# Two 64-row tiles for keys and values in a streaming cross-attention kernel

**Profile.** How to read it: one execution, slowest core, us unless ns; L and a number is a source line. 1 busy time by engine, 2 the same in 40 slices (tenths; PEclk the granted TensorE clock), 3 DMA queues, 4 the chain that set the end, 5 groups by cost and what they waited for, 6 DMA issues and landing times.

```text
span 329.4 us, 14778 instructions
## 1 busy us (share of the span) xinstructions
PE 318.8 (97%) x6281; PEld 259.1 (79%) x6284; DVE 146.5 (44%) x292; ACT 251.8 (76%) x321; POOL 66.0 (20%) x73
## 2 busy tenths in 40 slices
PE   8899999999999999999999999999999999989894
PEld 3678888888888888888888888888888888757462
DVE  7531484835535334445254262344442444434671
ACT  5688888888888888888888888888888888841130
POOL 7421212212121211212121211212121211002000
PEclk9999999999999999999999999999999999999999
DMA  6567745537454373373454543633723744109300
GB/s 184 160 191 234 240 170 175 199 103 255 142 210 138 100 257 109 112 254 99 149 202 140 192 160 110 241 125 96 270 82 130 238 134 174 50 2 356 158 2 23
DMA packets 35702, 52.43 MB, mean 159 GB/s; under 512 B 6740, under 2 KB 26964, under 8 KB 33620
## 3 DMA queue, kind: packets, MB, share of 16 engines
q1 hardware_dynamic: 35380, 51.76, 47.3%
q10 hardware_dynamic: 288, 0.20, 0.2%
HBM read 32.52 MB, written 0.13 MB: 99 GB/s over the span
## 4 chain that ended last, share of the span: by engine, by line
PE 91%; DVE 5%; ACT 1%; issue 1%; DVEq 0%; ACTq 0%
PE o_ps L499 27%; PE k_ps L447 21%; PE v_ps L463 19%; PE s_ps L484 16%; ACT weights_f L677 1%; PE v_ps L1401 1%; PE s_ps L1368 1%; DVE kst L787 1%; PE k_ps L1389 1%; DVE attn L1146 0%; PE s_ps L1316 0%; DVE hid_sum L1216 0%; PE o_ps L1284 0%; PE s_ps L1431 0%; PE s_ps L1284 0%
## 5 line engine op out<-in xcount | busy, mean ns | idle before, releaser
L677 ACT ACTIVATE weights_f<-s_ps 128x1024 f32<-128x1024 f32 x196 | 189.9, 1021 | 40.5 <-PE s_ps L484 39.9
L406 POOL TENSOR_TENSOR ctx_lo<-ctx_f,ctx_hi 128x512 f16<-128x512 f32 x49 | 56.7, 1156 | 209.6 <-ACT ctx_hi L653 208.0
L499 PE MATMUL o_ps<-weights_f,v_st 128*17 128x128 f32 x3136 | 95.7, 273 | 0.2 <-ACT weights_f L677 0.2
L726 DVE SCALAR_TENSOR_TENSOR k_lo<-k_ps,k_hi 128x512 f16<-128x512 f32 x49 | 33.8, 691 | 136.3 <-ACT k_hi L659 136.3
L499 PEld LDWEIGHTS o_ps<-weights_f,v_st 128*17 128x17 f32 x3136 | 81.1, 97 | 5.8 <-ACT weights_f L677 0.5
L484 PE MATMUL s_ps<-q_st,kst 64*128 64x128 f16 x1568 | 61.5, 217 | 0.5 <-ACT weights_f L677 0.4
L484 PEld LDWEIGHTS s_ps<-q_st,kst 64*128 64x128 f16 x1568 | 44.0, 94 | 21.9 <-issue 17.5
L447 PE MATMUL k_ps<-ctx_hi,wk_hi 128*128 128x256 f16 x192 | 37.1, 275 | 0.7 <-DVE k_lo L726 0.7
L463 PE MATMUL v_ps<-wv_hi,ctx_hi 128*128 128x256 f16 x196 | 37.4, 273 | 0.0
L463 PE MATMUL v_ps<-wv_lo,ctx_hi 128*128 128x256 f16 x196 | 37.4, 273 | 0.0
L463 PE MATMUL v_ps<-wv_hi,ctx_lo 128*128 128x256 f16 x196 | 37.4, 273 | 0.0
(11 more groups left out here) (202 smaller groups left out, 166.2 us busy)
## 6 DMA issues: line engine op xcount, KB each, us to landing
ctx_f<-in_ctx_t SPq DMA_DIRECT2D x49, 256.0 KB, 2.8
kst<-k_hi SPq DMA_DIRECT2D x98, 128.0 KB, 2.1
stage<-in_m SPq DMA_DIRECT2D x12, 1024.0 KB, 5.0
kst<-k_lo SPq DMA_DIRECT2D x49, 128.0 KB, 2.1
m_sb<-in_m SPq DMA_DIRECT2D x4, 1024.0 KB, 8.5
w_sb<-in_w SPq DMA_DIRECT2D x1, 768.0 KB
stage<-in_wk SPq DMA_DIRECT2D x1, 256.0 KB, 3.0
wq_sb<-in_wq SPq DMA_DIRECT2D x2, 128.0 KB, 4.2
```

Source lines behind the costliest of these rows:

```text
L406: nc.gpsimd.tensor_tensor(ctx_lo[b][:, :, :], ctx_f[c.parity(k)][:, :, :], ctx_hi[b][:, :, :], ALU.subtract).then_inc(s("ctx_lo"), 1)
L499: mm = nc.tensor.matmul(o_ps[half][PR * j:PR * j + VC, col:col + T], v_st[b][:, t, half * HH + h, :], weights_of(c, i)[:, w:w + T], start= ...
L677: nc.scalar.activation(weights_of(c, i)[:, :], s_ps[i % 2][:, :], ACT.Exp).then_inc(s("weights"), 1)
L726: nc.vector.scalar_tensor_tensor(out=k_lo[b][:, :, :], in0=k_ps3, scalar=1.0 / GROWN, in1=k_hi[b][:, :, :], op0=ALU.mult, op1=ALU.subtract ...
```

**Starting point.**

| what | value |
|---|---|
| median of 3 runs | 332.36 us (331.58 to 335.02) |
| the profiled execution's own time | 331.24 us |
| its span | 329.4 us |
| TensorE matmul busy | 318.8 us (97%) |
| ScalarE busy | 251.8 us (76%) |
| VectorE busy | 146.5 us (44%) |
| GpSimd busy | 66.0 us (20%) |
| granted TensorE clock | 1.00 |
| TensorE busy from 60 to 249 us | 189.00 of 189.00 us |
| keys' high half on ScalarE | 49 of 599 ns each |

**Computes.**

```python
q = proj(xq, Wq)          # 128 x 256, 16 heads of 16
k = proj(xk, Wk)          # 12544 x 256, xk = xv = ctx_1024
v = proj(xv, Wv)          # 12544 x 256
dot = scaling * jnp.einsum('bmhf,bnhf->bhmn', q, k)
attn = jax.nn.softmax(dot, axis=-1)
out = jnp.einsum('bhmn,bnhf->bmhf', attn, v)
```

**Patch.** Keys (of chunk c+2) and values (of chunk c+1) are now issued alternately: each former 128-row matmul becomes two of 64 rows. In part 0 the keys take rows 0 to 63 of each block and the values rows 64 to 127; in part 1 it is the other way round. Between the parts stands score tile 2, and after part 1 score tile 3. Part 1 waits for the end of part 0 (the semaphore "upper"). The two result banks come complete together at the end of part 1. The keys' high half is computed by VectorE instead of ScalarE. The opening (the first two chunks' keys) and the last two steps keep the former form.

```diff
--- before.py
+++ after.py
@@ -466,6 +466,41 @@
             if t == KEYT - 1:
                 mm.then_inc(s("values"), 1)
 
+        def pe_projections(pe, s, c, part):
+
+            bk, bv = c.ring(AHEAD), c.ring(1)
+
+            def keys(m, n, a):
+                w, src = ((wk_hi, ctx_hi), (wk_lo, ctx_hi), (wk_hi, ctx_lo))[n // KT]
+                rows = slice(TILE * a, TILE * a + TILE)
+                return nc.tensor.matmul(k_ps3[:, m, :], w[rows, n % KT, m * P:(m + 1) * P], src[bk][rows, n % KT, :],
+                                        start=(part == 0 and m == 0 and n == 0), stop=(part == 1 and n == 3 * KT - 1),
+                                        skip_group_check=True)
+
+            def values(t, n, a):
+                src, w = ((ctx_hi, wv_hi), (ctx_hi, wv_lo), (ctx_lo, wv_hi))[n // KT]
+                rows = slice(TILE * a, TILE * a + TILE)
+                return nc.tensor.matmul(v_ps3[:, t, :], src[bv][rows, n % KT, t * P:(t + 1) * P], w[rows, n % KT, :],
+                                        start=(part == 0 and t == 0 and n == 0), stop=(part == 1 and n == 3 * KT - 1),
+                                        skip_group_check=True)
+
+            if part == 0:
+                pe.wait_ge(s("ctx_lo"), c.n(AHEAD + 1))
+                if c.has(AHEAD - 1):
+                    pe.wait_ge(s("k_lo"), c.n(AHEAD))
+                pe.wait_ge(s("v_ready"), c.n(1))
+            else:
+                pe.wait_ge(s("upper"), c.n(1))
+            for m in range(KT):
+                for n in range(3 * KT):
+                    k_mm = keys(m, n, part)
+                    v_mm = values(m, n, 1 - part)
+            if part == 0:
+                v_mm.then_inc(s("upper"), 1)
+            else:
+                k_mm.then_inc(s("keys"), 1)
+                v_mm.then_inc(s("values"), 1)
+
         def pe_scores(pe, s, c, i):
 
             t, half = i // 2, i % 2
@@ -623,12 +658,13 @@
                     for i in (0, 1):
                         pe_scores(pe, s, c, i)
                 if c.has(AHEAD):
-                    for m in range(KT):
-                        pe_keys(pe, s, c, AHEAD, m)
-                if c.has(1):
+                    pe_projections(pe, s, c, 0)
+                    pe_scores(pe, s, c, 2)
+                    pe_projections(pe, s, c, 1)
+                    pe_scores(pe, s, c, 3)
+                elif c.has(1):
                     for t in range(KEYT):
                         pe_values(pe, s, c, 1, t)
-                if not final:
                     for i in (2, 3):
                         pe_scores(pe, s, c, i)
                 if c.has(-1):
@@ -716,9 +752,14 @@
                     act_weights(act, s, c, i)
                     if i == 1 and c.has(AHEAD + 1):
                         act_ctx_hi(act, s, c, AHEAD + 1)
-                    if i == 1 and c.has(AHEAD):
-                        act_keys(act, s, c, AHEAD)
             chunks(act, body)
+
+        def dve_high_keys(dve, s, c, k):
+            dve.wait_ge(s("keys"), c.n(k + 1))
+            if c.has(k - KBUF):
+                dve.wait_ge(s(f"stack{c.parity(k)}"), 16 * NDMA * c.fills(k - KBUF))
+            nc.vector.tensor_scalar(k_hi[c.parity(k)][:, :, :], k_ps3, 1.0 / GROWN, None, ALU.mult)\
+              .then_inc(s("k_hi"), 1)
 
         def dve_keys(dve, s, c, k):
             b = c.parity(k)
@@ -816,6 +857,7 @@
 
             def body(c):
                 if c.has(AHEAD):
+                    dve_high_keys(dve, s, c, AHEAD)
                     dve_keys(dve, s, c, AHEAD)
                 if c.has(1):
                     dve_values(dve, s, c, 1)
```

**Predicted.** The prediction took TensorE to bound the kernel and summed 332.4 + 4.7 (pace of the projections) + 1 (part 1's wait) = 338 us; leaning slightly lower, it said 337 us, range 325 to 345 us.

**Outcome.** New time over old: 1.0079, so slower.

The changed kernel takes 335.0 us in the median of 20 executions (331.88 to 341.93), the kernel before 331.64 us (20 executions, 330.70 to 335.02). The ratio is 1.0079, with a 95% interval of 1.0055 to 1.0102: slower by about 0.8%. The ratio compares only executions within 1.5% of each kernel's fastest, which leaves out 4 of the changed kernel's 20, and is therefore smaller than 335.0 / 331.64 = 1.010. The profiled execution took 332.0 us, so it is one of the quicker ones.

A forecast was written before the change was run, and what follows sets the result against it.

The forecast's parts named there:

- The pace of the key and value products: Projections on TensorE: a pair of 64-row matmuls takes up to 121 ns, not 114; taken as 0.10 us a step, 4.7 us.
- VectorE's three passes: VectorE in each step: one more 0.68 us pass; three end 2.1 us after part 1, next projections start after 2.97 us.
- The second half of the products waits for the first half's last matmul: Between part 0 and part 1: 0.01 to 0.03 us a step exposed beside score tile 2, about 1 us.
- Taking the high half from ScalarE gains nothing by itself: Keys' high half, 0.60 us on ScalarE: ScalarE waits for TensorE, so moving it saves no time.
- The strongest way to the other side: Projections: independent tiles, 107 ns a pair, 7 ns gone from 24 slots; about 325 us; chance 0.28 (faster by over 1%).

The follow-up runs named there:

- the second profile: The changed kernel executed and profiled once more with nothing altered, beside the other experiments; median 335.0 us, ratio 1.0070.

**Why the prediction was wrong.**

The prediction said 337 us, 1.4% slower, because a pair of 64-row matmuls would cost more than the one matmul that it replaces. The kernel did become slower, to 335.0 us, but by 0.8% and for another reason: the step that was to cost time saved it, and that the direction was right is luck. **The main cause is the wait for VectorE: the change left the keys' and values' PSUM banks 0.43 us of slack, where they had 2.15 and 2.88 us, so that VectorE's waits for the 1 MB loads of expert weights reach TensorE.** In the profile after, the steps with this wait hold 6.2 of the 9.9 us by which steps are longer than undisturbed ones. With 11 of the 12 loads left out and all of VectorE's instructions kept, the changed kernel's ratio to the kernel before went from 1.0079 to 0.9852, 7.5 us. That takes away the loads' traffic too; but with all loads kept and issued about 3 us sooner VectorE never waited for one, and TensorE's wait for the values fell from 5.7 to 0.7 us (the time went to another wait instead, for the keys' layout behind the load, and the kernel took 331.5 us). And with all loads kept in place but taken up one step later within the loop, two of the loop's long steps, 0.8 and 0.9 us over, became 5.51 us, and the kernel took 331.5 us.

- *The pace of the key and value products (forecast: +0.10 us a step, +4.7 us). Wrong in sign.* An undisturbed step went from 5.70 to 5.51 us, worth 9 us in 47 steps. The error was to divide whole blocks by their matmuls: 16 score matmuls in 0.55 us were taken as 69 ns a pair, 24 projections in 2.73 us as 114 ns each. Both blocks contain a change of matmul shape (between 128-row and 64-row) of 0.11 us. Inside a run a score pair takes 0.22 / 4 = 55 ns and a projection 1.31 / 12 = 109 ns, in either shape. The chain of waits of the kernel before held the clue: two blocks of 12 equal matmuls, 1.42 us the one behind the scores and 1.31 the one behind its like. The kernel with the 64-row tiles alone has the 5.51 us, the one with the high half on VectorE alone the 5.70, so it is the tiles that give it.
- *VectorE's three passes (2.1 us) fit before the next products, 2.97 us after the last ones: 0.9 us of slack. Wrong, and this step decided the outcome.* The 2.1 us were nearly right: the passes end 2.2 us after the second half of the products (153.71 to 155.92). But the next products come 2.64 us after it, which leaves 0.43 us. The forecast had taken 0.55 us for the one score tile between them; those 0.55 us are the block of 16 matmuls that holds two tiles, and the one tile takes 0.22. Above all the sum held only the three passes. The same in-order queue holds the splits of the expert weights, 2.1 us for half a tile, and ahead of each the wait for its load. The profile of before showed that wait, 11.0 us over 10 times, on an engine that was not the bottleneck; it cost nothing because its consumers had 2 to 3 us to spare. With the high half on VectorE and keys and values as before, a wait of 3.46 us for a load cost 0.3 us and one of 2.91 us nothing; in the changed kernel one of 1.57 us, with a split behind it that took 0.85 us longer than usual, cost 1.38.
- *The second half of the products waits for the first half's last matmul (forecast: 0.01 to 0.03 us a step). Right*: the second half takes 1.33 us, the first 1.31.
- *Taking the high half from ScalarE gains nothing by itself. Right*: that move alone gave 331.9 us, ratio 1.0004. Together with the tiles it costs, which the prediction did not reckon with. With the tiles and the high half back on ScalarE the kernel took 331.7 us in the median (ratio 0.9941) against 335.0; VectorE starts its first key pass 0.8 us later in the step (4.33 us into it instead of 3.52), and the waits on the values shrank from 5.7 to 2.6 us.
- *The strongest way to the other side (325 us: pairs at 107 ns, and 7 ns gone from each of 24 slots).* Its size was near, 0.17 us a step where 0.195 were saved, but partly by luck: the pace stayed 109 ns a pair, and what went were two changes of shape of 0.11 us. With the loads left out the kernel came to 327.6 us.

A second, smaller part of the excess, 2.0 us of 9.9, is in the third step. There the keys' layout is issued later than before (its high half at 26.08 us instead of 24.37), into a stretch where the DMA queues bring the other weights, and the chain of waits leads through the 5.92 us that the low half of the keys took to land. In the same stretch stands a hole of 1.10 us within a block of weighted sums that no wait in the profile explains. Its cause is open, as is that of the 1.0 and 0.7 us lost in the 6th and 12th steps (1.6 us each in the second profile); those two were gone with 11 loads left out, so they hang on the loads in some way.

The profiles do not show a third part, TensorE's granted clock. In ten of the changed kernel's 20 executions it was 0.997 or more in the mean, and they took 333.5 us in the median; in the other ten it was 0.983 to 0.995, and they took 336.4. The kernel before was executed 31 times beside the experiments: 25 executions had 0.997 or more and took 331.5 us, five had 0.988 and took 333.5, and one, of 622 us, is left aside. So 2.0 of the 3.4 us between the medians are there at the full clock too, and the rest goes with a lower clock in more of the executions. No trace of one of these is at hand, so what lowered the clock in them is open.

**What to carry to other kernels.**

Before two results are made to come complete together, or one more pass is put on an engine, list everything in that engine's queue, waits included, and compare the latest possible end with the earliest next use of the buffer: idle time that costs nothing is paid for by slack, and the slack is what such a change spends. Get the pace of matmuls from the middle of a run of equal shapes, and count the changes of shape as a term of their own (here 0.11 us each). And when a late load is moved forward in a queue, look for the deadline of what it now stands in front of.

**What the runs showed of the hardware.**

VectorE's splits ran slower where they met GpSimd's pass. Timeline of the changed kernel, 64.8 to 70 us:

```profile
66.28 1.40 POOL L406 TENSOR_TENSOR ctx_lo<-ctx_f,ctx_hi 128x512 f16<-128x512 f32 x1 [4.60 <-ACT ctx_hi L689]
66.70 2.14 DVE L876 SCALAR_TENSOR_TENSOR m_lo<-stage,m_hi 128x512 f16<-128x512 f32 x2
```

Two of these took 2.14 us, where two take 1.29 us when GpSimd is idle (49.13 us, same kernel), and the longest single one took 1.65 us instead of 0.69. GpSimd's own pass took 1.40 us instead of 1.16. The split was pushed into GpSimd's pass by the late load, so the lateness fed itself; with 11 loads left out m_lo's mean fell from 780 to 690 ns. The Trainium skill, "SBUF — State Buffer", section "SBUF: two separate sides", states that VectorE and GpSimd share a port pair that one instruction holds to its end, also for a VectorE instruction with two SBUF inputs; m_lo has two, and the trace agrees with it: GpSimd's pass reads SBUF, as the page asks of the other party, and the first of the two splits began at 66.70 us and ended at 68.24, 0.55 us after GpSimd's pass.

After TensorE had stood 3.3 us for the keys' low half in the kernel with 11 loads left out, its granted clock was 0.76 in the mean from 41.5 to 48.6 us, that is, partly at 1.2 instead of 2.4 GHz, and the step that began at 41.5 us took 7.10 us instead of 5.51. A wait in the opening can therefore cost more than its own length: this one was followed by 1.6 us more.
